# GpSimd's gathers of units 0 and 1 without the waits for ring steps, and unit 3's transpose moved to layer 2 of unit 1

## The edit

GpSimd's waits for ring steps are left out for units 0 and 1. Its portions of gathers around those units are cut anew: four more behind unit 0, twelve instead of fourteen within unit 1, four instead of six behind it, so that the total at the end of unit 1 is the same. Unit 3's transpose moves from layer 1 of unit 2 (before its second group) to layer 2 of unit 1 (before its fifth group), and ScalarE's copy and store of it move to behind layer 0 of unit 2.

```diff
--- before.py
+++ after.py
@@ -397,18 +397,22 @@
             gather(FJS[1])
             gather(8)
             for p in range(NU):
-                before, after = {0: ((2, 2, 2, 2), 0), 1: ((4, 4, 3, 3), 6)}.get(p, ((3, 3, 3, 3), 4))
-                pool.wait_ge(ring_ready, layer1_turn(p, 0) + 1)
+                before, after = {0: ((2, 2, 2, 2), 4), 1: ((4, 8, 0, 0), 4)}.get(p, ((3, 3, 3, 3), 4))
+                if p >= SMALL:
+                    pool.wait_ge(ring_ready, layer1_turn(p, 0) + 1)
                 if p == 0:
                     sum_z(0, 0)
                 gather(before[0])
-                pool.wait_ge(ring_ready, layer1_turn(p, 2) + 1)
+                if p >= SMALL:
+                    pool.wait_ge(ring_ready, layer1_turn(p, 2) + 1)
                 if 1 <= p < NU - 1:
                     sum_z(p - 1, 2)
                 gather(before[1])
-                pool.wait_ge(ring_ready, layer1_turn(p, 4) + 1)
+                if p >= SMALL:
+                    pool.wait_ge(ring_ready, layer1_turn(p, 4) + 1)
                 gather(before[2])
-                pool.wait_ge(ring_ready, layer1_turn(p, 6) + 1)
+                if p >= SMALL:
+                    pool.wait_ge(ring_ready, layer1_turn(p, 6) + 1)
                 if 1 <= p < NU - 1:
                     far_products(p + 1)
                 gather(before[3])
@@ -546,15 +550,13 @@
                 if p == NU - 1:
                     finish_h2(i - 1)
                     act.wait_ge(h2_ready, i)
-                if p == 2:
-                    copy_x0(3)
                 if p + 1 < NU:
                     act.wait_ge(x0_copied, p + 2)
                     copy_rep(p + 1)
                 layer1_done(p)
                 if p + 1 < NU:
                     layer0_done(p + 1)
-                if p + 2 < NU and p != 1:
+                if p + 2 < NU:
                     copy_x0(p + 2)
                 if q == 0 and i:
                     finish_h1(i - 1)
@@ -843,8 +845,6 @@
                     if p == NU - 1 and g == 2:
                         pe.wait_ge(x0_copied, NU)
                         mlp_h2(i - 1)
-                    if p == 2 and g == 1:
-                        transpose_x0(3)
                     layer1_group(p, g)
                 if p + 1 < NU:
                     layer0(p + 1)
@@ -853,7 +853,7 @@
                         layer2_group(p - 1, n)
                 begin_unit(p, 2)
                 for n in range(DEFERRED if p == NU - 2 else NG):
-                    if p + 2 < NU and p != 1 and n == (1 if p else 5):
+                    if p + 2 < NU and n == {0: 5, 1: 4}.get(p, 1):
                         transpose_x0(p + 2)
                     if n == 3 and q == 0 and i:
                         pe.wait_ge(ring_ready, layer0_turn(p + 1, G0 - 1) + 1)
```

## The computation

```python
e = stack([tbl_f[ids[:, f]] for f in range(32)], axis=1)      # (512, 32, 16)
x0 = xk = e
for W in (W0, W1, W2):                                        # (32, 32 or 64, 64)
    xk = relu(einsum('bmd,bhd,mhk->bkd', x0, xk, W))
    outs.append(sum(xk, axis=2))
z = concatenate(outs, axis=1)                                 # (512, 192)
h = maximum(concatenate([z, dense_ctx], axis=1) @ W_top1 + b_top1, 0)
h = maximum(h @ W_top2 + b_top2, 0)
y = h @ W_top3
```

## The kernel as it stood

| | us |
|---|---|
| device time, median of 3 runs (lowest, highest) | 343.04 (342.26, 343.22) |
| the profiled execution's own time | 345.76 |
| span of its trace | 344.0 |
| TensorE busy | 306.9 (89% of the span) |
| VectorE busy | 291.4 (85%) |
| GpSimd busy | 234.2 (68%) |
| ScalarE busy | 93.8 (27%) |
| TensorE busy in 63 to 112 us | 38.6 of 49.0 |
| TensorE busy in 112 to 320 us | 206.1 of 208.0 |

### One profiled run, no edit

How to read it: one execution, slowest core, us unless ns; L and a number is a source line. 1 busy time by engine, 2 the same in 40 slices (tenths; PEclk the granted TensorE clock), 3 DMA queues, 4 the chain that set the end, 5 groups by cost and what they waited for, 6 DMA issues and landing times.

```text
span 344.0 us, 4493 instructions
## 1 busy us (share of the span) xinstructions
PE 306.9 (89%) x1766; PEld 147.6 (43%) x1766; DVE 291.4 (85%) x169; ACT 93.8 (27%) x183; POOL 234.2 (68%) x246
## 2 busy tenths in 40 slices
PE   0197689697967999999999999999999999999997
PEld 0194456263323335643334346533343364443246
DVE  2008699899959999799999999999999989996960
ACT  1001330530163011821082115510541137005112
POOL 4777775787749977498789876887795105910940
PEclk9998989898988899999999999999999999999999
DMA  6569667995695699177937991479649931400000
GB/s 209 148 196 366 178 249 234 409 394 183 195 401 239 236 403 406 49 263 277 412 140 236 410 410 37 183 258 391 263 109 416 422 131 63 183 0 2 0 0 2
DMA packets 23791, 78.27 MB, mean 228 GB/s; under 512 B 11509, under 2 KB 16121, under 8 KB 18522
## 3 DMA queue, kind: packets, MB, share of 16 engines
q1 hardware_dynamic: 12466, 75.35, 56.7%
q10 hardware_dynamic: 7208, 1.58, 2.3%
q0 software_dynamic: 4096, 1.06, 2.3%
HBM read 76.40 MB, written 1.57 MB: 227 GB/s over the span
## 4 chain that ended last, share of the span: by engine, by line
PE 41%; DMA 18%; POOL 14%; DVE 12%; issue 10%; ACT 2%; SPq 2%; ACTq 0%; DVEq 0%; POOLq 0%
PE acc L693 30%; POOL gath L359 12%; DMA x0far<-x_scratch 6%; DMA gath<-table,rows_sb 5%; DVE x0sh_own L634 5%; DMA x0sh_own<-x_scratch 4%; PE x_ps L693 3%; DVE x0sh_shared L634 3%; DMA x_scratch<-x_t 3%; DVE ring L618 3%; PE aux L815 2%; ACT x_ps L431 2%; PE aux L714 1%; POOL relu_z L368 1%; DVE x0sh_shared L629 1%
## 5 line engine op out<-in xcount | busy, mean ns | idle before, releaser
L693 PE MATMUL acc<-ring,w_sb 128*64 128x512 f32 (+1 forms) x720 | 150.2, 568 | 11.6 <-DVE ring L605 9.7
L359 POOL DMA_INDIRECT gath<-table,rows_sb x128 | 122.2, 954 | 42.8 <-issue 32.5
L618 DVE TENSOR_TENSOR ring<-x0sh_own,x_ps 128x2048 f32<-128x2048 f32 (+1 forms) x54 | 106.6, 2040 | 0.0
L693 PEld LDWEIGHTS acc<-ring,w_sb 128*64 128x64 f32 x720 | 62.6, 143 | 90.3 <-issue 64.0
L392 POOL TENSOR_TENSOR x0sh_own<-x0sh_own,x_sb 128x1024 f32<-128x1024 f32 (+1 forms) x34 | 75.4, 2253 | 35.2 <-ACT x_sb L431 35.1
L693 PE MATMUL acc<-x0sh_own,w_sb 128*64 128x512 f32 (+1 forms) x384 | 75.6, 541 | 0.3 <-DVE x0sh_own L634 0.3
L634 DVE TENSOR_TENSOR x0sh_own<-x0sh_own,x_ps 128x2048 f32<-128x2048 f32 (+1 forms) x36 | 68.1, 1952 | 0.0
L605 DVE TENSOR_TENSOR ring<-x0sh_own,aux 128x2048 f32<-128x2048 f32 (+1 forms) x18 | 36.4, 2044 | 27.3 <-DMA x0sh_own<-x_scratch 19.1
L431 ACT ACTIVATE x_ps<-acc 64x512 f32<-64x512 f32 (+1 forms) x70 | 36.9, 527 | 76.2 <-PE acc L693 58.7
L693 PEld LDWEIGHTS acc<-x0sh_own,w_sb 128*64 128x64 f32 x384 | 26.8, 137 | 42.5 <-issue 35.2
L618 DVE TENSOR_TENSOR ring<-x0sh_shared,x_ps 128x2048 f32<-128x2048 f32 (+1 forms) x18 | 36.0, 2040 | 0.0
(11 more groups left out here) (53 smaller groups left out, 127.3 us busy)
## 6 DMA issues: line engine op xcount, KB each, us to landing
x0sh_own<-x_scratch SPq DMA_DIRECT2D x14, 2048.0 KB, 14.5
x0sh_own<-x_scratch SPq DMA_DIRECT2D x18, 1024.0 KB, 8.3
x0sh_shared<-x_scratch SPq DMA_DIRECT2D x7, 2048.0 KB, 7.8
x0rep<-x_scratch SPq DMA_DIRECT2D x7, 512.0 KB
gath<-table,rows_sb POOLq DMA_INDIRECT x128
x0sh_own<-x_scratch SPq DMA_DIRECT2D x4, 512.0 KB, 5.3
x0sh_shared<-x_scratch SPq DMA_DIRECT2D x2, 1024.0 KB, 9.0
w_sb<-w SPq DMA_DIRECT2D x2, 512.0 KB, 6.4
```

Of the source, the lines that this page charges most:

```text
L359: pool.indirect_dma_start(out=gath[p % 2][:, D * jj:D * jj + D], out_offset=None, in_=table, in_offset=bass.IndirectOffsetOnAxis(ap=rows_s ...
L618: nc.vector.tensor_tensor(by_tile(ring_slot(p, turn), p), by_tile(x0_chunks(p, GC * g, GC), p), over_tiles(x1_ps, p, GC), ALU.mult).then_i ...
L693: last = nc.tensor.matmul(to[64 * t:64 * t + 64, 0:n], w, prod[:, n * t:n * t + n], start=start, stop=stop)
```

## On the chip

Change in run time: -0.76%.

The changed kernel took 340.35 us (median of 12 runs, 338.26 to 342.47), the kernel before 343.02 us (median of 12, 341.37 to 344.65) beside it: a ratio of 0.9924, with an interval of 0.9895 to 0.9952.

The account below looks back on a forecast made before the run. The prediction took VectorE to set the pace around the change. From 343.02 us, 4.4 us of copy waits plus part of the 2.0 us x2 wait, some 5.3 us in all, gave 337.8 us, range 335.8 to 340.4.

Parts of the forecast that it names:

- The prediction's first term: Between layers 1 and 2 of unit 2, VectorE's waits for unit 3's copies both go: 3.92 + 0.52 = 4.4 us.
- The steps to it: Unit 3's last gather starts near 71.5 us, its transpose runs by about 77.5 us, and copy, store and loads follow earlier.
- One step: Unit 3's chain of copy, store and load moves up by 5.5 to 7 us, more than VectorE's 4.4 us of waits.
- The first step that failed: Before VectorE's layer 1 of unit 2: no change counted in the sum.
- The second step that failed: At unit 4's transpose, TensorE loses its 2.52 us wait for gathers, since GpSimd no longer stands for x0far before the last three.
- the last term of the sum: In unit 3, VectorE's 2.01 us wait for x2 shrinks or goes, as TensorE reaches layer 1 earlier; part of it counted.
- The two failed terms: Nothing counted before VectorE's layer 1 of unit 2, and TensorE's 2.52 us wait for unit 4's gathers going.

## Looking back

### Why the direction was right and the size was not

The main cause of the measured 2.7 us is that VectorE no longer waits for unit 3's shifted copies of x0. In two traces of the kernel before it stood 4.4 and 4.0 us there, between layer 1 of unit 2 and layer 2 of it, and in two traces of the changed kernel 0. The way from VectorE's first product of layer 1 of unit 2 to its first of layer 2 took 26.59 and 26.16 us before (76.19 to 102.78 and 74.19 to 100.35 us) and 21.98 us after in both traces. Behind the start of layer 2 of unit 3 hardly anything differs: from there to the end of the span it is 203.9 and 203.7 us before and 203.4 and 203.8 us after.

Point by point:

- The prediction's first term, 4.4 us for VectorE's waits on unit 3's copies, was right: 26.4 - 22.0 = 4.4 us in the mean of two traces each. The steps to it held in the main: the last gather of unit 3 started at 69.96 us and the transpose ran at 76.69 us (forecast 71.5 us and by 77.5 us); the gather started earlier and took longer to land, 6.69 us, than forecast, and the two cancel. One step was off: the loads moved up by 4.8 us (2.8 us in the second pair of traces) and not by 5.5 to 7, as ScalarE's store took 5.48 us in place of 3.17 us. That was still enough.
- Both parts of the change are needed for the gain. With the gathers alone the kernel took 341.75 us beside 343.10 us, with a ratio of 1.0012 (0.9966 to 1.0058), so no gain is established, though in its one trace the wait for unit 3's copies was gone too. With the transpose alone it took 346.87 us, since TensorE stood 7.86 us for gathers that had not come. Both together gave 0.9901 (0.9857 to 0.9946) in the same session. Why the gathers alone do not gain as much is not shown.
- The first step that failed: the sum took all up to VectorE's layer 1 of unit 2 as unchanged and put it at nothing. From VectorE's layer 1 of unit 1 to its layer 1 of unit 2 it took 23.16, 21.84 and 23.00 us in the three traces with the old gathers (two of the kernel before, one with the transpose alone), and 25.47, 23.15, 23.88 and 23.19 us in the four traces with all the new gathers: 22.7 against 23.9 us in the mean, about 1.3 us given back. Two of the four are no longer than the longest of the old ones, so the size is rough. One part, about 0.3 us in the mean, is shown by rows: GpSimd makes the far products of unit 2 after sixteen gathers in place of eleven, 19.19 and 19.09 us after that same start instead of 16.06 us, and TensorE waited up to 3.04 us for them (0.64 us before) and VectorE 0.59 and 0.44 us for x1 in two of the four. The rows of the far products, first of the kernel before and then of the changed one:

```profile
69.09 0.46 POOL L385 TENSOR_TENSOR x0far<-x0far 128x128 f32<-128x128 f32 x1
...
70.91 0.48 POOL L385 TENSOR_TENSOR x0far<-x0far 128x128 f32<-128x128 f32 x1
```

- The rest of it, about 0.9 us in the mean, is in the waits for unit 2's copies, 0.87 to 3.87 us with the new gathers against 0.32 to 1.55 us with the old. In the two traces with the longest waits the way from the first load to the first product took 8.6 and 8.2 us, in the other two with the new gathers 6.2 and 6.0 us, and 6.5 and 7.2 us in two with the old (in the third the first product did not wait). So the loads were slower in two executions of four; that the gathers beside them are the cause is argued. With the first four gathers left out the stretch took 22.43 us, and the kernel 338.74 us, but that edit also brought the far products forward, and its ratio overlaps that of the changed kernel.
- The second step that failed was the gain of TensorE, that its 2.52 us wait for unit 4's gathers would go because GpSimd no longer stands for x0far. GpSimd's stand did shrink, from 3.15 us to 0.51 us in the first trace of each, and unit 4's last gather started at 98.28 and 98.93 us in place of 104.56 and 101.91 us; but it still landed about 6 us after its start, and TensorE comes to the transpose 2.5 to 4 us earlier too. It waited 0.59 and 2.80 us in the two traces of the changed kernel. With unit 4's last three gathers left out the wait was gone and the kernel took 339.42 us, a ratio that also overlaps that of the changed kernel.
- So the last term of the sum, part of the 2.01 us wait for x2 (some 0.9 us), brought nothing that the traces show. It was read from one execution: in a second trace of the same kernel it was 0, and in the two of the changed kernel 0 and 1.88 us, so the mean is about 1 us on either side. In the traces it went less with the length of TensorE's wait for unit 4's gathers than with TensorE's clock behind it: where the clock fell (waits of 2.52, 2.80 and 1.95 us, in one trace each of the kernel before, the changed kernel and the gathers alone) VectorE then waited 2.01, 1.88 and 1.07 us for x2, and where it stayed at full speed (waits of 2.62, 0.59 and 1.64 us, in the other traces of the kernel before and the changed kernel and with the first four gathers left out) not at all. The one trace that does not fit is that with the transpose alone: there VectorE waited 2.37 us for x2 at full clock, after TensorE had stood 2.70 us for sums of GpSimd.

In the two traces of each kernel the terms add up: 4.4 us gained in unit 2's layer 1 and layer 0, 1.3 us given back before it (layer 1 of unit 2 started at 76.19 and 74.19 us before, at 77.19 and 75.85 us after), 0.1 us gained from layer 1 of unit 3 to layer 2 of it (24.08 and 22.10 against 21.98 and 23.94 us) and 0.2 us from there to the end make 3.4 us between the traces, beside 2.7 and 2.9 us between the medians. The two failed terms rest on few traces with a spread of 1 to 2 us; the medians with gathers left out point to them but do not establish them, as the intervals of the ratios, 0.9867 (0.9808 to 0.9926) and 0.9881 (0.9821 to 0.9941), overlap that of the changed kernel.

### What to carry to other kernels

A wait that stands in every trace, here 4 us for copies that start late, is a good term of a sum. A wait of 1 to 3 us that depends on which of two engines comes last should be read from more than one execution before it is counted. When work is issued earlier on an engine with one order of work, look at what now stands behind it, here the far products of the next unit. And if a consumer is moved ahead of its old place, its producer must be moved first: the same transpose that belongs to the gain behind earlier gathers cost about 3.8 us without them.

### What the runs showed of the hardware

**The same wait does not always cost the same clock.** TensorE waited 2.62 us for unit 4's gathers in the second trace of the kernel before and 2.80 us in the second of the changed one. The granted clock in stretches of 2 us (the number after the five busy times) and TensorE's timeline in that trace of the kernel before:

```profile
106.00:108.00 2.00, 0.36 (x6) 0.36 (x8) 2.00 (x2) 0.33 (x1) 2.00 (x2) 1.00 0.10 36
...
107.64 0.66 PE L714 MATMUL aux<-ident,gath 128*64 128x128 f32 x8 [2.62 <-DMA gath<-table,rows_sb]
108.13 1.89 PE L693 MATMUL acc<-x0sh_shared,w_sb 128*64 128x512 f32 x8
```

The granted clock in that trace of the changed kernel (its timeline stands above, with the second trace of it):

```profile
104.00:106.00 2.00, 0.69 (x6) 0.70 (x8) 2.00 (x2) 0.14 (x1) 2.00 (x2) 0.82 0.06 25
106.00:108.00 2.00, 2.00 (x11) 0.77 (x10) 2.00 (x2) 0.38 (x1) 2.00 (x1) 0.50 0.09 20
```

In the first it stayed at 1.00 (2.4 GHz) and the transpose took 0.66 us; in the second it fell to 0.50 (1.2 GHz), the transpose took 1.12 us and the eight contractions behind it 3.12 us, where they took 1.89 us in the other. VectorE's wait for x2 in unit 3 was then 0 in the first and 1.88 us in the second. With the gathers alone the clock fell to 0.50 behind a wait of 1.95 us, while with the first four gathers left out it stayed at 1.00 through a wait of 1.64 us. The Trainium skill (TensorE: Matmul & The Clock Gate, Part 1: The HAM clock gate) names the same two levels, lets recent activity choose between them and says that the transition varies from run to run; the 1.00 and 0.50 of these rows agree with that. The kernel before spread over 339.39 to 345.74 us in 25 runs; that this clock is a part of the spread is likely, but was only argued.

**A gather of 8 KB lands later where the DMA engines carry more.** From its start to its landing it took 2.28 us at 172 us of the changed kernel's first trace, where the DMA engines moved 8 GB/s, and 6.69 and 6.10 us at 70 and 98 us, where they moved 328 and 330 GB/s. In the first trace of the kernel before it took 3.07 us at 80 us, beside 131 GB/s, and 5.92 us at 105 us, beside 252 GB/s. The Trainium skill (DMA: Bandwidth & Descriptors, Anatomy of one DMA — SWDGE (gpsimd) path) gives some 2.0 us of fixed cost for a transfer issued by GpSimd. The quiet gather agrees with it; for the two under load the measured 6 us decide.
